# A hand-ordered opening of a wavelet, attention and mixture-of-experts tower, with the band weights moved to the scalar engine

## The chip, the core and the metric

The kernel runs on one core of a Trainium2 chip. A core has five engines that run their own instruction streams in order and meet only at semaphores: TensorE (PE in the profile, its weight loads PEld), VectorE (DVE), ScalarE (ACT), GpSimd (POOL) and SyncE (SP, which here only issues DMAs). The metric is the device time of one execution in microseconds (us), the median over plain runs; the profile comes from one further execution.

## The reference

Sixteen images of 256 x 256 go through three stages, each added to the one before:

1. A wavelet stage: a three-level Haar transform of each image; the coarsest coefficients are scaled by a sigmoid of one dot product, and the detail bands of each level by a softmax over three dot products; then the inverse transform gives `h`.
2. A splat attention: tokens of the normalised `h` get affinities to 16 centres, `exp(-0.5 * dist_sq / scale^2)` divided by their sum, are summed into the 16 states and read back; the result is added to `h`.
3. A transformer block on the normalised sum: 16-head attention, then a router that picks two of eight experts for each of 4096 tokens, the experts' two matrix products with a gelu between, and a weighted sum.

Cut to what the change touches:

```python
for _ in range(3):
    cur, h, v, d = _dwt2(cur); details.append((h, v, d))
aw = sigmoid(cur.reshape(B, -1) @ Wa + ba)
rec = cur * aw[:, :, None]
for (h, v, d), (Wd, bd) in zip(reversed(details), det_params):
    w = softmax(stack([h, v, d], 1).reshape(B, -1) @ Wd + bd)
    rec = _idwt2(rec, h * w[:, 0], v * w[:, 1], d * w[:, 2])
```

## The kernel before

An image lies in SBUF as 128 partitions x 4 blocks x 128 columns. One orthogonal 128 x 128 Haar matrix does all three levels at once, on the columns (`columns`) and then on the rows (`coefs`). The 128 columns of the coefficients fall into level groups of 64, 32, 16 and 16; a partition's own level and the group give the weight that a coefficient gets.

For each image the opening of the kernel does this:

- `columns(n)` and `coefs(n)` on PE, each followed by a copy out of PSUM on ACT (`column_in`, `coefs_in`).
- `dots(n)` on DVE: ten multiply-and-sum instructions, which give each partition's share of the ten logits.
- For a group of four images (`NB = 4`), `logits(b)` on PE sums over partitions, `band_logits(b)` on DVE adds the bias and subtracts the maximum, `band_exps(b)` on ACT takes the exponentials, and `band_weights(b)` on DVE makes the weight of each partition and column group, `bandw`.
- On POOL one instruction for each image multiplies the coefficients by `bandw`, spread over 8 column groups of 16 (L667).
- `rows_half(n)` on PE (4 matmuls, L1545), a copy on ACT (L756), `rows_whole(n)` on PE (1 matmul, L1552), a copy on ACT (L760): the inverse transform. Both results lie in one PSUM buffer each, so image n+1 follows image n in lockstep.

The later stages run in rounds, a software pipeline over the images. The function `image_round(i)` of each engine works on several images at once: `front_stats(i+5)`, `front_turned(i+4)`, `splat_products(i+4)`, the affinities, `splat_sums` and `splat_states` of image i+3, the projections `project_k` and `project_q` of i+2, the first scores and their maxima of i+1, the second scores, exponentials and context of i, and the tail of i-1 to i-3. Rounds -5 to -1 fill that pipeline, so in them most of the pieces are left out.

The order of all this is the order in which each engine's block is written. A list `DWT_REST` names the pieces for PE and ACT: images 5 to 15 in, then the inverses of four images, `logits` of the next group, one round, the inverses of the next four images, and so on; round -4 stands after the first four inverses, round -1 after the last four. DVE and POOL have the same sequence by hand. On DVE, `head_columns` (8 copies that reorder the query and key weights, L1066) stands ahead of `dots(0)`, and `product_constant` (a copy of a 256 x 256 product) behind `dots(3)`. SP issues the loads and stores of each round; the query and key parts are restacked by DMA (`stacks`), once `k_high`, `k_low`, `q_high` and `q_low` are done.

Round 0, the first round with second scores, begins on PE with the scores of L1669. From there on the work is the same for each image until the routing (about 640 us) and the experts (from about 690 us).

Of the kernel before, what the change touches and what calls it, by code (L numbers as in the profile page):

```python
# [44 lines left out]
GROUPS = ((0, 4), (4, 6), (6, 7), (7, 8))  # L45
# [66 lines left out]
def build(nc, ctx, a, out):  # L112
# [55 lines left out]
    pick8 = a1(80).rearrange("p (g b) -> p g b", g=8)  # L168
# [3 lines left out]
    picked = a1(NB * 80).rearrange("p (i g b) -> p i g b", i=NB, g=8)  # L172
    s3, r3 = (a1(NB * 3).rearrange("p (i l) -> p i l", i=NB) for _ in range(2))
    bandw = a1(B * 8).rearrange("p (i g) -> p i g", g=8)
# [224 lines left out]

    def inverses(lo, hi):  # L400

        order = [("half", lo)]
        for n in range(lo + 1, hi):
            order += [("half", n), ("whole", n - 1)]
        return order + [("whole", hi - 1)]


    DWT_REST = [("in", 5), ("in", 6), ("in", 7), ("in", 8), ("prep", 0), ("in", 9), ("in", 10), ("prep", 1), ("in", 11), ("in", 12), ("logits", 0)]
    DWT_REST += [("in", 13), ("in", 14), ("in", 15), ("last", 15)]
    DWT_REST += inverses(0, NB) + [("logits", 1), ("round", -4)]  # L410
    DWT_REST += inverses(NB, 2 * NB) + [("logits", 2), ("round", -3)]
    DWT_REST += inverses(2 * NB, 3 * NB) + [("logits", 3), ("round", -2)]
    DWT_REST += inverses(3 * NB, B)
    LATER_ROUNDS = range(-1, LAST_ROUND + 1)
# [107 lines left out]
    def _(pool):  # L522
# [188 lines left out]
    def _(act):  # L711
# [50 lines left out]
        turned_haar()  # L762
        column_in(0)
        column_in(1)
        coefs_in(0)
        column_in(2)
        coefs_in(1)
        vertical_maps()
        column_in(3)
        coefs_in(2)  # L770
        column_in(4)
        coefs_in(3)
        turned_maps()
        act.wait_ge(const_ld, 16 * 20)
        s.activation(affT[:, 1:2], affT[:, 0:1], ACT.Exp).then_inc(prep_act, 1)
        s.activation(turned_ctx[0:K, 0:256], zs, ACT.Square, accum_out=affT[:, 2:3]).then_inc(prep_act, 1)
# [152 lines left out]

        for kind, n in DWT_REST:  # L930
            if kind == "in":
                column_in(n)
                coefs_in(n - 1)
            elif kind == "last":
                coefs_in(n)
            elif kind == "logits":
                band_exps(n)
            elif kind == "half":
                rows_half(n)
            elif kind == "whole":  # L940
                rows_whole(n)
            elif kind == "round":
                image_round(n)
        for i in LATER_ROUNDS:
            image_round(i)
# [43 lines left out]
    def _(dve):  # L989
# [35 lines left out]
        for r, (lo, hi) in enumerate(GROUPS):  # L1025
            v.tensor_copy(pick8[:, lo:hi], pick10[:, r:r + 1].broadcast_to([P, hi - lo, 10]))
# [31 lines left out]
        coarse_maps()  # L1058

        dve.wait_ge(const_ld, 16 * 20)  # L1060
        for raw, w in ((wraw_q, wq), (wraw_k, wk_)):
            heads = raw.rearrange("p c (a o r d) -> p c o r d a", a=4, o=2, r=2)
            cols = w.rearrange("p c (o r d a) -> p c o r d a", o=2, r=2, d=DH)
            for o in range(2):
                for r in range(2):
                    last = v.tensor_copy(cols[:, :, o, r], heads[:, :, o, r])  # L1066
# [869 lines left out]
```

## Time and profile before

| | |
|---|---|
| Median of 3 runs | 1144.2 us (1143.69 to 1146.01) |
| Profiled execution | 1150.62 us, span 1148.6 us |
| PE busy, share of the span | 987.2 us, 86% |
| DVE | 715.1 us, 62% |
| ACT | 503.0 us, 44% |
| POOL | 538.9 us, 47% |
| Mean granted TensorE clock | 0.88 |
| Chain that ended last | PE 73%, DVE 13%, issue 5%, POOL 3%, ACT 3%, DMA 2% |

The profiled execution took 6.4 us more than the median of the plain runs. The page gives the busy time of each engine, the span in 40 slices of 28.7 us with a digit for each engine's busy share and for the granted TensorE clock, and the chain of work that ended last. The shares are means over stages with quite different limits: the opening up to about 177 us, the rounds up to about 640 us, the routing, and the experts. The trace can be asked for one stage alone, which is what the rows below do. A granted clock of 1.00 is 2.4 GHz and 0.50 is 1.2 GHz; a mean in between is a stretch with both.

### The profile page before, as it was taken

Reading aid. Unit: us, or ns where it says so; the run is one execution under the profiler, and the core shown is the slowest. Engines: PE = TensorE matmul, PEld = TensorE weight load, DVE = VectorE, ACT = ScalarE, POOL = GpSimd, SP = SyncE. Lnnn points to the kernel's source line nnn. Section 1 sums busy time; section 2 is a strip of 40 time slices with the busy share of each in tenths; the row PEclk is TensorE's granted clock in tenths of the full one; section 3 lists DMA queues with packets and bytes.
Section 4 is the critical chain, followed back from the end, with each engine's and each line's share of the span. In section 5 each row is a group of like instructions: output and inputs, shape, how many; then the busy total and the mean of one; then the engine's idle time right before and its main releaser. Section 6 shows DMA issues by size and latency. Waiting matters only on the chain.

```text
span 1148.6 us, 25238 instructions
## 1 busy us (share of the span) xinstructions
PE 987.2 (86%) x7915; PEld 721.1 (63%) x7916; DVE 715.1 (62%) x1853; ACT 503.0 (44%) x992; POOL 538.9 (47%) x640
## 2 busy tenths in 40 slices
PE   6966678999999999999885136999999999999995
PEld 4654445555555555555443124888888888888884
DVE  6975336877787888787763572555455455554552
ACT  3531335666666667675654123233332333323321
POOL 6121200144565566555558342555555555555543
PEclk9975678988898999898986557999999999999998
DMA  8000001223333333333423401232231321323320
GB/s 239 1 1 10 28 20 57 66 75 81 89 111 81 99 103 103 85 101 89 110 64 97 73 0 28 44 46 48 49 47 38 48 39 37 46 46 50 46 38 4
DMA packets 75869, 69.93 MB, mean 61 GB/s; under 512 B 22144, under 2 KB 68512, under 8 KB 75680
## 3 DMA queue, kind: packets, MB, share of 16 engines
q0 software_dynamic: 20240, 24.77, 13.6%
q1 hardware_dynamic: 54224, 43.64, 12.6%
q10 hardware_dynamic: 1344, 0.74, 0.2%
q8 instruction: 34, 0.56, 0.2%
q14 instruction: 27, 0.22, 0.1%
HBM read 35.00 MB, written 22.84 MB: 50 GB/s over the span
## 4 chain that ended last, share of the span: by engine, by line
PE 73%; DVE 13%; issue 5%; POOL 3%; ACT 3%; DMA 2%; SPq 0%; POOLq 0%; DVEq 0%; ACTq 0%
PE big L1893 18%; PE acc L1903 18%; PE big L1669 6%; PE acc L1728 5%; DVE work L1195 4%; PE py L1662 3%; PE py L1640 3%; PE acc L1640 2%; PE px L1610 2%; PE big L1545 2%; PE py L1740 2%; PE big L1552 2%; PE px L1618 2%; PE px L1602 1%; DMA expert_w<-in_x 1%
## 5 line engine op out<-in xcount | busy, mean ns | idle before, releaser
L970 ACT ACTIVATE work<-big,work 128x256 f32<-128x256 f32 x312 | 122.2, 476 | 278.7 <-DVE work L1437 237.0
L1893 PE MATMUL big<-work,expert_w 128*128 128x256 f16 x1872 | 216.8, 275 | 3.2 <-ACT work L963 2.1
L1903 PE MATMUL acc<-expert_w,work 128*128 x1872 | 212.4, 274 | 5.0 <-DVE work L1437 5.0
L1195 DVE TENSOR_REDUCE work<-big 128x4 f32<-128x1024 f32 x128 | 155.8, 1217 | 96.5 <-PE big L1669 96.3
L1893 PEld LDWEIGHTS big<-work,expert_w 128*128 x1872 | 183.2, 98 | 30.5 <-issue 3.6
L1903 PEld LDWEIGHTS acc<-expert_w,work 128*128 128x128 f16 x1872 | 182.2, 98 | 26.5 <-issue 5.2
L694 POOL DMA_INDIRECT out<-work,sidx x78 | 130.5, 1673 | 48.6 <-POOL sidx L691 33.6
L1669 PE MATMUL big<-work 64*128 64x256 f16 x1024 | 106.6, 296 | 20.1 <-DVE work L1195 15.5
L1458 DVE SCALAR_TENSOR_TENSOR work<-acc,work 128x256 f32<-128x256 f32 x78 | 34.2, 480 | 115.1 <-PE acc L1903 100.5
L686 POOL DMA_INDIRECT work<-m_rows,gidx x78 | 81.3, 1042 | 45.2 <-POOL gidx L683 33.3
L1437 DVE TENSOR_TENSOR work<-work 128x1024 bf16<-128x1024 f32 x78 | 95.6, 1226 | 2.7
L1669 PEld LDWEIGHTS big<-work 64*128 64x128 f16 x1024 | 31.3, 97 | 98.6 <-issue 65.4
L636 POOL TENSOR_TENSOR expert_w<-work,expert_w 128x512 bf16<-128x512 f32 x64 | 74.0, 1156 | 5.2
L596 POOL TENSOR_TENSOR work<-work,halfneg 128x4 f32<-128x4 f32 x16 | 16.1, 1009 | 121.9 <-DVE work L1183 121.9
L852 ACT ACTIVATE expert_w<-big 128x1024 f32<-128x1024 f32 x64 | 65.2, 1019 | 15.0 <-PE big L1669 14.3
L852 ACT ACTIVATE work<-big 128x1024 f32<-128x1024 f32 x64 | 65.1, 1017 | 9.8 <-PE big L1669 8.8
L631 POOL CAST expert_w<-work 128x512 f16<-128x512 f32 x64 | 39.0, 610 | 45.8 <-ACT work L857 28.9
L780 ACT ACTIVATE expert_w<-expert_w,work 128x256 f32<-128x256 f32 x96 | 52.1, 591 | 6.7 <-POOL work L598 4.2
L1435 DVE CAST work<-work 128x1024 f16<-128x1024 f32 x78 | 53.5, 686 | 0.0
L691 POOL COPY sidx<-dst_idx 128x2 uint32 (+1 forms) x39 | 15.4, 395 | 78.8 <-DVE work L1458 78.8
L667 POOL TENSOR_TENSOR expert_w<-expert_w 128x512 f32<-128x512 f32 x16 | 17.0, 1093 | 69.1 <-DVE expert_w L1110 69.1
L1443 DVE TENSOR_TENSOR work<-work 128x4 f32<-128x4 f32 x39 | 6.4, 165 | 67.8 <-PE py L1880 67.8
(319 smaller groups left out, 1702.4 us busy)
## 6 DMA issues: line engine op xcount, KB each, us to landing
work<-in_L_ffn_W SPq DMA_DIRECT2D x64, 256.0 KB, 2.8
work<-expert_w SPq DMA_DIRECT2D x96, 128.0 KB, 2.1
out<-expert_w SPq DMA_DIRECT2D x16, 256.0 KB, 2.2
out<-expert_w POOLq DMA_DIRECT2D x16, 256.0 KB, 5.0
m_rows<-work SPq DMA_DIRECT2D x16, 256.0 KB, 2.7
expert_w<-in_x SPq DMA_DIRECT2D x3, 1024.0 KB, 16.7
work<-m_rows,gidx POOLq DMA_INDIRECT x78, 2.9
out<-work,sidx POOLq DMA_INDIRECT x78, 3.9
```

Of the source, the lines that this page charges most:

```text
L636: g.tensor_tensor(lo[:, part_], raw, hi[:, part_], ALU.subtract).then_inc(w_lo.sem, 1)
L686: g.indirect_dma_start(xg[:, t, :].bitcast(U16), None, m_dram, bass.IndirectOffsetOnAxis(ap=gidx[:, t:t + 1], axis=0)).then_inc(x_in.sem, 16)
L694: g.indirect_dma_start(sums, bass.IndirectOffsetOnAxis(ap=sidx[:, t:t + 1], axis=0), ys[:, t, :], None, bounds_check=T - 1, oob_is_err=Fal ...
L852: s.activation(probs[u % 4].rearrange("p r c q -> p (r c q)"), big[:, 1, :], ACT.Exp, scale=float(DH) ** -0.5).then_inc(exp_done.sem, 1)
L970: last = s.activation(hf[:, f, :], big[:, half, k * TT:(k + 1) * TT], ACT.Gelu_apprx_tanh, bias=b1e[:, bass.ds(e * FC + f, 1)], scale=1.0 ...
L1195: v.tensor_reduce(mx[:, :, :, u].rearrange("p c r -> p r c"), big[:, 0, :].rearrange("p (r c k) -> p r c k", r=2, c=NS), AX.X, ALU.max, ne ...
L1437: v.tensor_tensor(h_lo[:, sl], hf[:, sl], h_hi[:, sl], ALU.subtract).then_inc(split_done.sem, 1)
L1640: last = t_.matmul(dst[:, o * 256:(o + 1) * 256], w[:, c, o * P:(o + 1) * P], hhT[i % 3][:, c, :], start=(c == 0), stop=(c == NC - 1))
L1669: last = t_.matmul(dst[:, r * 512 + c * 256:r * 512 + (c + 1) * 256], x[rows, s, c * P:(c + 1) * P], y[rows, s, :], start=True, stop=True)
L1728: last = t_.matmul(acc[32 * j:32 * j + 32, n, :], vext[:, c, h, :], probs[(2 * n + j // 2) % 4][:, j % 2, c, :], start=(c == 0), stop=(c = ...
L1893: last = t_.matmul(dst, w[:, bass.ds(e * (NC * F) + (c * F + f * P), P)], x[:, c, :], start=(n == 0 and c == 0), stop=(n == 2 and c == NC ...
L1903: last = t_.matmul(acc[:, 2 * t, :], x[:, f, t * P:(t + 1) * P], w[:, bass.ds(e * (FC * D) + f * D, D)], start=(f == 0 and n == 0), stop=( ...
```

## The change

Four things are changed.

1. The pieces of the wavelet stage, the inverses and the rounds -5 to -1 are no longer placed by `DWT_REST` and `image_round`. On PE, ACT and DVE their order is written out call by call, and pieces of several images and stages stand between each other. On PE, ACT and DVE the rounds then begin with round 0. POOL and SP keep `image_round` from round -5.
2. The band weights are applied by ACT (`bands_scaled`): four instructions for an image, for 64, 32, 16 and 16 columns of the four blocks, each with one column of `bandw` as its scale. The POOL instruction (L667) is gone. `bandw` has 4 columns for an image in place of 8, and `pick8` and its making are gone.
3. `head_columns` and `product_constant` on DVE stand behind `dots(6)`. `product_prep` on PE, on which `product_constant` waits, stands behind `coefs(15)`. `turned_maps` stands ahead of `columns(4)`.
4. Two waits are added on PE: `logits(b)` waits until `band_logits(b-1)` has read the PSUM buffer (`exp_in`), and `front_turned(i)` until `splat_states(i-1)` has been read (`z_ready`).

The diff, cut; of the three lists of calls a few lines stand:

```diff
-GROUPS = ((0, 4), (4, 6), (6, 7), (7, 8))
+GROUPS = ((0, 64), (64, 96), (96, 112), (112, 128))
...
-    DWT_REST += inverses(0, NB) + [("logits", 1), ("round", -4)]
-    DWT_REST += inverses(NB, 2 * NB) + [("logits", 2), ("round", -3)]
...
@@ GpSimd @@
-        for n in range(B):
-            if n and n % NB == 0:
-                image_round(FIRST_ROUND - 1 + n // NB)
-            pool.wait_ge(bandw_ready, n // NB + 1)
-            bands = xv(n).rearrange("p b (g c) -> p b g c", g=8)
-            g.tensor_tensor(bands, bands, bandw[:, n].unsqueeze(1).unsqueeze(3).broadcast_to([P, 4, 8, P // 8]), ALU.mult).then_inc(z_ready_w, 1)
-        for i in range(-2, LAST_ROUND + 1):
+        for i in range(FIRST_ROUND, LAST_ROUND + 1):
             image_round(i)
@@ ScalarE @@
+        def bands_scaled(n):
+            act.wait_ge(bandw_ready, n // NB + 1)
+            for g, (lo, hi) in enumerate(GROUPS):
+                last = s.activation(xv(n)[:, :, lo:hi], xv(n)[:, :, lo:hi], ACT.Copy, scale=bandw[:, n, g:g + 1])
+            last.then_inc(z_ready_w, 1)
...
+        coefs_in(14)
+        bands_scaled(0)
+        coefs_in(15)
+        bands_scaled(1)
+        rows_half(0)
+        bands_scaled(2)
+        rows_whole(0)
...
@@ VectorE @@
-            step(v.tensor_tensor(picked, w10.unsqueeze(2).broadcast_to([P, NB, 8, 10]), pick8.unsqueeze(1).broadcast_to([P, NB, 8, 10]), ALU.mult))
+            step(v.tensor_tensor(picked, w10.unsqueeze(2).broadcast_to([P, NB, 4, 10]), pick10.unsqueeze(1).broadcast_to([P, NB, 4, 10]), ALU.mult))
...
         dots(6)
+        head_columns()
+        product_constant()
         dots(7)
+        front_stats(0)
         dots(8)
         band_logits(1)
-        image_round(-5)
         dots(9)
         band_weights(1)
-        image_round(-4)
+        distances(0)
         dots(10)
+        affinities(0)
         dots(11)
...
@@ TensorE @@
             if b == 0:
                 pe.wait_ge(maps_ready, 1)
+            else:
+                pe.wait_ge(exp_in, b)
...
             t0_ready.wait(pe, i, 1)
+            z_ready.prior(pe, i, 1)
...
-        for i in LATER_ROUNDS:
+        for i in range(LAST_ROUND + 1):
             image_round(i)
```

PE behind `splat_sums(0)`, before. L1618 is `splat_states(0)`, L1588 `front_turned(1)`, L1602 `splat_products(1)`, L1628 `splat_output(0)`, L1545 a `rows_half` and L1552 a `rows_whole`:

```order
L1618 MATMUL px<-mats,work 16x256 x2
L1588 MATMUL px<-ident,expert_w 128x128 x4
L1602 MATMUL px<-cT,expert_w 128x16 x4
L1628 MATMUL px<-expert_w 128x256 x2
L1545 MATMUL big<-expert_w 128x128 x8
L1552 MATMUL big<-expert_w 128x512
```

The same place on PE now, by the line numbers of the changed kernel: L1713 `splat_states(0)`, L1658 a `rows_whole`, L1682 `front_turned(1)`, L1651 a `rows_half`, L1697 `splat_products(1)`, L1723 `splat_output(0)`:

```order
L1713 MATMUL px<-mats,work 16x256 x2
L1658 MATMUL big<-expert_w 128x512
L1682 MATMUL px<-ident,expert_w 128x128 x4
L1651 MATMUL big<-expert_w 128x128 x4
L1697 MATMUL px<-cT,expert_w 128x16 x4
L1658 MATMUL big<-expert_w 128x512
L1723 MATMUL px<-expert_w 128x256 x2
L1651 MATMUL big<-expert_w 128x128 x4
```

What stood as four pieces of one round in a row now has an inverse's piece between every two of them; before, the inverses of images 8 to 11 stood behind the whole round.

ACT from the copy of `splat_sums(0)`, before. L798 and L799 are that copy, L803 `splat_states(0)`, L780 `front_tokens(1)`, L790 `front_turned(1)`, L794 `affinities(1)`, L756 and L760 the copies of an inverse:

```order
L798 COPY work<-px 128x32
L799 COPY expert_w<-px 16x256
L803 COPY expert_w<-px 16x256
L780 ACTIVATE expert_w<-expert_w,work 128x256 x2
L790 COPY expert_w<-px 128x512
L794 ACTIVATE work<-work 128x32
L756 COPY expert_w<-big 128x512 x2
L760 COPY expert_w<-big 128x512
```

The same place on ACT now: L771 and L772 `splat_sums(0)`, L753 `front_tokens(1)`, L776 `splat_states(0)`, L744 and L740 the copies of an inverse, L728 and L729 `band_exps(2)`, L763 `front_turned(1)`, L735 `bands_scaled(8)`:

```order
L771 COPY work<-px 128x32
L772 COPY expert_w<-px 16x256
L753 ACTIVATE expert_w<-expert_w,work 128x256 x2
L776 COPY expert_w<-px 16x256
L744 COPY expert_w<-big 128x512
L728 ACTIVATE expert_w<-expert_w 128x4x9
L729 ACTIVATE expert_w<-expert_w 128x4
L763 COPY expert_w<-px 128x512
L740 COPY expert_w<-big 128x512
L735 ACTIVATE expert_w<-expert_w 128x4x64
L735 ACTIVATE expert_w<-expert_w 128x4x32
L735 ACTIVATE expert_w<-expert_w 128x4x16 x2
```

On ACT the exponentials of group 2 and the scaling of image 8 now stand between pieces of the attention of images 0 and 1; before, group 2's exponentials stood ahead of this place and no scaling stood on this engine.

## Rows read from the trace of the kernel before

**Rows 1.** The page's slices: busy tenths of PE, and the granted clock
```profile
PE   6966678999999999999885136999999999999995
PEclk9975678988898999898986557999999999999998
```

**Rows 2.** Stretches of the span: first row the columns
```profile
core 0: us, PE busy (x) PEld busy (x) DVE busy (x) ACT busy (x) POOL busy (x), PEclk, DMA share, GB/s
51.70:177.05 125.35, 85.45 (x378) 58.46 (x379) 68.97 (x350) 37.89 (x80) 25.25 (x39) 0.71 0.05 18
...
92.80:111.91 19.11, 14.80 (x48) 10.18 (x49) 8.23 (x50) 3.78 (x9) 3.17 (x6) 0.50 0.04 15
...
177.05:204.60 27.55, 24.67 (x181) 13.76 (x181) 17.66 (x42) 16.66 (x27) 2.44 (x6) 0.81 0.12 40
```

**Rows 3.** The timeline: start, us, what, idle before; scaling on POOL, inverse, round 0
```profile
50.44 4.65 POOL L667 TENSOR_TENSOR expert_w<-expert_w 128x512 f32<-128x512 f32 x4 [32.16 <-DVE expert_w L1110]
51.73 1.13 PE L1545 MATMUL big<-expert_w 128*128 128x128 f32 x8 [0.77 <-POOL expert_w L667]
...
123.03 3.11 POOL L667 TENSOR_TENSOR expert_w<-expert_w 128x512 f32<-128x512 f32 x3 [19.27 <-DVE expert_w L1110]
...
177.05 1.04 PE L1669 MATMUL big<-work 64*128 64x256 f16 x8
```

**Rows 4.** Stretches that hold one piece of DVE each, columns as in rows 2
```profile
24.90:26.91 2.01, 2.01 (x18) 1.77 (x17) 1.77 (x8) 1.13 (x3) 0.00 (x0) 1.00 0.68 183
41.42:44.00 2.58, 2.58 (x21) 2.10 (x19) 2.54 (x20) 1.76 (x3) 0.00 (x0) 1.00 0.03 6
50.27:56.24 5.97, 4.44 (x26) 2.91 (x25) 5.97 (x21) 2.72 (x5) 4.65 (x4) 1.00 0.00 0
44.70:45.66 0.96, 0.96 (x9) 0.96 (x9) 0.89 (x9) 0.00 (x0) 0.00 (x0) 1.00 0.00 0
48.12:50.27 2.15, 2.15 (x12) 1.37 (x11) 2.01 (x16) 1.39 (x3) 0.00 (x0) 1.00 0.00 0
63.73:64.94 1.21, 0.00 (x0) 0.00 (x0) 1.14 (x8) 0.33 (x2) 0.00 (x0) 0.77 0.00 0
102.77:103.41 0.64, 0.00 (x0) 0.00 (x0) 0.57 (x3) 0.00 (x0) 0.00 (x0) 0.50 0.00 0
156.02:156.82 0.80, 0.39 (x4) 0.11 (x4) 0.70 (x6) 0.00 (x0) 0.00 (x0) 1.00 0.00 0
157.87:159.22 1.35, 1.15 (x10) 0.41 (x9) 1.28 (x9) 0.44 (x2) 0.00 (x0) 1.00 0.00 0
105.63:106.35 0.72, 0.72 (x4) 0.72 (x5) 0.72 (x2) 0.00 (x0) 0.00 (x0) 0.50 0.00 0
```

**Rows 5.** Stretches that hold one piece of PE each, all at the full clock
```profile
53.62:54.59 0.97, 0.97 (x8) 0.97 (x9) 0.97 (x3) 0.00 (x0) 0.97 (x2) 1.00 0.00 0
54.59:55.52 0.93, 0.93 (x4) 0.22 (x3) 0.93 (x5) 0.59 (x1) 0.50 (x1) 1.00 0.00 0
43.04:44.52 1.48, 1.48 (x16) 1.48 (x14) 0.93 (x10) 0.58 (x1) 0.00 (x0) 1.00 0.00 0
194.05:195.97 1.92, 1.92 (x10) 1.44 (x9) 0.69 (x1) 1.32 (x3) 0.00 (x0) 1.00 0.03 9
189.82:190.41 0.59, 0.59 (x6) 0.42 (x5) 0.48 (x1) 0.59 (x2) 0.00 (x0) 1.00 0.00 0
198.21:199.20 0.99, 0.99 (x10) 0.96 (x8) 0.02 (x1) 0.88 (x1) 0.00 (x0) 1.00 0.71 240
156.88:158.17 1.29, 1.29 (x12) 1.07 (x14) 1.29 (x2) 0.00 (x0) 0.00 (x0) 1.00 0.00 0
190.41:190.80 0.39, 0.39 (x5) 0.11 (x4) 0.39 (x1) 0.39 (x2) 0.00 (x0) 1.00 0.00 0
```

**Rows 6.** Groups of ACT by line over the whole span: count, busy, mean ns, idle
```profile
L780 ACT ACTIVATE expert_w<-expert_w,work 128x256 f32<-128x256 f32 x96 | 52.1, 591 | 6.7 <-POOL work L598 4.2 <-POOL work L588 2.2
...
L954 ACT ACTIVATE work<-work 128x624 f16<-128x624 f16 x8 | 6.5, 815 | 30.7 <-DVE work L1409 30.7
```

More of the change, by code:

```diff
@@ L928, in image_round @@
                 affinities(n4)
[L930 to L943, printed above, removed]
-        for i in LATER_ROUNDS:
+        turned_haar()
@@ new lines, in _ @@
+        bands_scaled(8)
+        affinities(1)
+        rows_whole(6)
+        bands_scaled(9)
+        rows_half(8)
+        rows_whole(7)
+        bands_scaled(10)
+        rows_whole(8)
+        rows_half(9)
+        splat_sums(1)
+        attention_input(0)
+        front_tokens(2)
+        splat_states(1)
+        rows_whole(9)
+        turned_input(0)
+        residual_input(0)
+        front_turned(2)
+        band_exps(3)
+        rows_half(10)
+        bands_scaled(11)
+        k_high(0)
@@ new lines, in _ @@
+        rows_whole(10)
+        q_high(0)
+        rows_half(11)
+        bands_scaled(12)
+        affinities(2)
+        bands_scaled(13)
+        rows_whole(11)
+        rows_half(12)
+        bands_scaled(14)
+        splat_sums(2)
+        bands_scaled(15)
+        rows_half(13)
+        splat_states(2)
+        attention_input(1)
+        rows_whole(12)
+        rows_half(14)
+        turned_input(1)
+        front_tokens(3)
+        k_high(1)
+        maximum_rows(0, 0)
+        rows_whole(13)
@@ L1291, in _ @@
         dots(3)
-        product_constant()
         dots(4)
@@ new lines, in _ @@
+        columns(11)
+        coefs(10)
+        columns(12)
+        logits(0)
+        coefs(11)
+        columns(13)
+        coefs(12)
+        columns(14)
+        coefs(13)
+        columns(15)
+        coefs(14)
+        coefs(15)
+        product_prep()
+        rows_half(0)
+        rows_whole(0)
+        rows_half(1)
+        logits(1)
+        rows_whole(1)
+        rows_half(2)
+        rows_half(3)
+        rows_whole(2)
+        front_turned(0)
+        rows_whole(3)
+        splat_products(0)
@@ new lines, in _ @@
+        rows_half(4)
+        rows_whole(4)
+        rows_half(5)
+        splat_sums(0)
+        rows_half(6)
+        logits(2)
+        splat_states(0)
+        rows_whole(5)
+        front_turned(1)
+        rows_half(7)
+        splat_products(1)
+        rows_whole(6)
+        splat_output(0)
+        rows_half(8)
+        rows_whole(7)
+        rows_half(9)
+        rows_whole(8)
+        splat_sums(1)
+        rows_whole(9)
+        splat_states(1)
+        rows_half(10)
+        attention_input(0)
@@ new lines, in _ @@
+        logits(3)
+        front_turned(2)
+        project_k(0)
+        rows_whole(10)
+        project_q(0)
+        rows_half(11)
+        splat_products(2)
+        rows_whole(11)
+        splat_output(1)
+        rows_half(12)
+        first_scores(0, 0)
+        splat_sums(2)
+        rows_half(13)
+        first_scores(0, 1)
+        splat_states(2)
+        rows_whole(12)
+        first_scores(0, 2)
+        rows_half(14)
+        attention_input(1)
+        rows_whole(13)
+        rows_half(15)
```

221 lines of the change are left out of this document (151 added, 70 removed).

## The prediction

> **What bounds the kernel now.** I read the page's slices first [rows 1]. They show a hole: from the second slice on, to about 170 us, PE is busy 5 to 8 tenths and its granted clock is between 0.5 and 0.8, while the rounds behind it stand at 8 to 9. Every piece that the change moves lies in that hole or just ahead of it. The next view is the table of stretches [rows 2]. The stretch from the first inverse (51.73 us) to round 0 (177.05 us, both [rows 3]) is 125.35 us long, and no engine fills it: PE is busy 85.45 us, DVE 68.97, ACT 37.89 and POOL 25.25. Each waits for another most of the time, at a mean granted clock of 0.71. So this stage is bound by latency. Its pieces follow each other in blocks: four inverses, then a round with one or two images in it, then the next four. The timeline shows the hinges [rows 3]: POOL gets its four scalings of a group when `band_weights` ends (50.4 us for the first group, 123.0 for the last; there are four such rows), and before the last of them it sat idle 19.27 us. From 177.05 us on, the program of both kernels is the same round by round, and what comes later depends on the opening only through its start. What the change is worth is therefore the shift of round 0.
>
> **The change, part by part.** With in-order engines a stretch can't be shorter than the work of its fullest engine, nor than a chain of handovers. I price the pieces from rows without stalls and look for the engine that ends last in each part.
>
> *Up to the first band weights.* `head_columns` leaves the place ahead of `dots(0)`; its window is 2.01 us, 1.77 of it busy [rows 4]. `product_constant`, one 512-wide copy, leaves the place behind `dots(3)`; I price it as the 512-wide addition at 105.63 us, 0.72 [rows 4]. The two instructions on `pick8` have half the columns, so `band_weights`, 2.15 us before, is taken as 2.0 (an estimate). Against that `turned_constants` still waits for PE, which is hardly earlier. I take 1.9 us off and keep 0 and 2.9 (all of it) as ends: first weights at 48.5 us instead of 50.4.
>
> *From there to the last group's logits DVE is the fullest.* In its new order stand, behind the first weights: ten `dots` at 2.58 = 25.8; `head_columns` 1.8 and `product_constant` 0.7; `front_stats` of three images at 1.21 = 3.6; `band_logits` twice 0.96 = 1.9 and `band_weights` twice 2.0 = 4.0; `distances` twice 0.64 = 1.3 and `affinities` twice 0.80 = 1.6; `splat_residual` 0.72; `splat_stats` 1.35 [rows 4]. The sum is 42.8 us. With some 0.1 us at each of ten handovers it is about 43.5, and `dots(15)` ends at 92. In this sum `dots` has the price that it has while POOL is silent. While POOL scales, the same ten instructions take 5.97 us [rows 4], 3.4 more; that stretch of before goes with the POOL instruction. If ACT's scaling slowed DVE in the same way, sixteen scalings would cost 16 x 3.4 / 4 = 14 us; ACT's copies run through the cheap `dots` at 41.42 (1.76 us of ACT busy in 2.58), so I take nothing.
>
> *Then PE is the fullest.* From `logits(3)` to round 0 its new order has: `logits` 1.48; five `rows_half` at 0.97 = 4.9; six `rows_whole` at 0.93 = 5.6; four projections at 1.92 = 7.7; three turnings of 0.59 = 1.8; five small products (`splat_products` twice, `splat_output` twice, `splat_states`) at 0.99 = 5.0; `splat_sums` 1.29; eight scores at 0.39 = 3.1; the turned maxima 0.3 (an estimate from the turnings) [rows 5]. The sum is 31.2 us, and round 0 could begin at 92 + 31.2 + 1 for handovers = 124 us.
>
> *ACT is no longer idle.* A scaling is four instructions on 256, 128, 64 and 64 columns of a partition. No row has that shape. The ends are one instruction of 624 columns, 0.815 us (L954), and four times the 256-column one with a scale and a bias from memory, 4 x 0.591 = 2.36 us (L780) [rows 6]. I take 1.2, nearer to the lower end, because three of the four have half the columns or fewer. Sixteen are 19 us (13 to 38). With the 37.89 us that ACT was busy before [rows 2] that makes 57 of the some 74 us from 50 to 124. So ACT doesn't bound either part, but it stands near enough that an inverse's copy often finds a scaling or a token copy ahead of it. I add 2 us for that (0 to 12).
>
> *The clock.* The sums hold for 2.4 GHz. Round 0 of before has the same mix of pieces, PE is busy 24.67 of 27.55 us, and still the mean granted clock is 0.81 [rows 2]. If the part that PE fills runs at 0.81, its 31.2 us become 38.5. In the part that DVE fills, PE has slack; only two `logits` and their round trips stand on the path, 1 us more. Together 8 us. Ends: 0 (all at 1.00), and 16 if that part were granted 0.66.
> TensorE: Matmul & The Clock Gate, "A second HAM failure mode: psum-queue depth-cycling", in the Trainium skill says that a kernel whose TensorE idles often and briefly between groups of matmuls swings between the two clock levels and pays at each return. By that rule alone dense order does not bring the full clock back, which is the first rival below. The trace agrees for round 0 (0.81 at 24.67 of 27.55 us busy).
>
> *The added waits.* `logits(b)` waits for `band_logits(b-1)`, which ended two `dots` earlier. `front_turned(i)` waits for `splat_states(i-1)`; in rounds a later piece ahead of it, `attention_input`, already waits for that, so it costs nothing there. In the opening it stands behind `front_tokens(i)`, which ACT does just ahead of the state's copy: 0.5 us at most, three times, under the 2 us for ACT. Behind both waits the inverse's next half is queued on PE; nothing else is lost, since `rows_half` needs ACT too. SP and POOL keep their order; POOL's short scales for `front_stats` now start without scalings ahead of them.
>
> *The sum.* 92 + 31.2 + 1 + 8 + 2 = 134 us for the start of round 0, instead of 177.05: 43 us. The profiled execution took 1150.62 us for a span of 1148.6 and would take 1107.6. It stood 6.4 us above the median of the plain runs (1144.2); the shift is the same for both, so I forecast 1144.2 - 43 = 1101 us.
>
> **The rivals.**
>
> *The clock stays low (slower than forecast).* For: in 92.80 to 111.91 us the clock was 0.50 throughout although PE was busy 14.80 of the 19.11 us [rows 2], so a drop can last. Against: at 53 to 55 us the same inverses ran at 1.00 [rows 5]. If the mean of the stage stays at 0.71, as now, the 31.2 us become 44, the DVE part loses some 3 us to slow round trips, and ACT's queue takes 5: 92 + 3 + 44 + 1 + 5 = 145, a shift of 32 and 1112 us. With ACT at its upper bound as well it would be about 155 and 1122.
>
> *The clock stays full (faster than forecast).* The new stretch has no gap as long as the waits of before. Then round 0 begins at 124 to 126 us, 52 us earlier: 1092 us.
>
> *Nothing overlaps (slower than before).* Place: the heads of the ACT and DVE queues. In a fixed order each scaling waits at the head of ACT's queue for its group's weights, and behind it stand the copies that PE needs for other images; if every engine so waits for the next, the 125.35 us stay, and the scalings, which POOL did beside the rest, come on top on ACT: 16 x 1.2 to 2.36 = 19 to 38 us, less the 14 us that `dots` no longer loses. Round 0 would come at 49.8 + 125.35 + 5 to 24 = 180 to 199 us, 3 to 22 later: 1147 to 1166 us. It decides from the point where the interleaving recovers less than about 5 us of the waits. Against it: PE's idle time in that stretch is 125.35 - 85.45 = 40 us even at the low clock, and in the new order other images' pieces stand in those places.
>
> *The shift is given back in the rounds.* If loads or stores set the rounds' pace, an earlier start would only wait. Against: PE is busy 24.67 of 27.55 us in round 0 and the DMA share is 0.12 [rows 2]. It would be 1144 us.
>
> **How the numbers follow.** Forecast 0.58, clock low 0.23, clock full 0.13, nothing overlaps 0.03, given back 0.03. The forecast's own range is 1093 to 1109 (the ends of the first part, of ACT and half of the clock's). For 8 in 10 I go out to the full clock on one side and to the low clock with part of ACT's bound on the other: 1087 to 1121. A measurement of this kernel tells about 0.2%, 2.3 us, from no change. Faster by more: 0.94. Within: 0.03. Slower: 0.03.
>
> **What would show it.** In the changed kernel's trace: the scores of L1764, second to the first half-and-whole pairs, start round 0 at 124 to 145 us; the first scaling on ACT (L735) starts near 48.5 us and its four instructions take about 1.2 us together; the ten `dots` never take more than 3 us beside it; `dots(15)` ends near 92 us; from there PE is busy over 85% of the time; the mean granted clock from 92 us to round 0 is about 0.8. From round 0 to the end the trace is as long as before, 1148.6 - 177.05 = 971.6 us. The prediction is wrong if round 0 starts where I say and the rounds behind it are longer by more than 5 us, if DVE idles over 8 us between 48.5 us and `dots(15)`, or if a scaling takes over 2 us.

## The result and the profile after

The changed kernel took 1093.1 us (median of 4 runs, 1085.0 to 1098.1), beside 1145.1 us for the kernel before in the same series: a ratio of 0.953, 95% interval 0.946 to 0.960. The forecast was 1101 us with a range of 1087 to 1121. The range held the time, and the forecast was 8 us too high. The ratios here are taken over executions within 1.5% of the fastest of the same kernel; in the tables below the medians of the changed kernel's second timing and of e9 also hold one execution each beyond that (1098.4 and 1101.4 us).

The page of the changed kernel, whose profiled execution took 1092.18 us: the span, two lines of the slices (27.3 us each), and the chain's shares.

```profile
span 1090.4 us, 25288 instructions
...
PE   6999999999999999998851259999999999999994
...
PEclk9989898888899989998875569999999999999998
...
PE 73%; DVE 15%; issue 5%; POOL 2%; ACT 2%; DMA 1%; ACTq 1%; POOLq 0%; DVEq 0%
```

The hole of [rows 1], which there takes the third to the sixth slice (PE at 6 to 7, the clock at 5 to 7), is gone: from the second slice on, up to the routing, PE stands at 9 and the clock at 8 or 9. The chain's shares have hardly moved; as means over 1090 us they don't show a change in one stage.

The stretches of the changed kernel. Their bounds are its own hinges: the first scaling, `logits(3)` and round 0, then the first exponential of round 0, the first expert matmul and the end.

```profile
core 0: us, PE busy (x) PEld busy (x) DVE busy (x) ACT busy (x) POOL busy (x), PEclk, DMA share, GB/s
47.78:91.99 44.21, 39.61 (x206) 27.43 (x205) 39.55 (x292) 32.35 (x89) 5.94 (x14) 0.88 0.02 7
91.99:122.45 30.46, 30.13 (x183) 20.80 (x184) 21.53 (x69) 22.58 (x58) 3.67 (x10) 1.00 0.19 63
123.10:641.20 518.10, 424.08 (x3259) 246.37 (x3255) 377.27 (x847) 299.24 (x512) 262.86 (x324) 0.83 0.31 82
641.20:1090.40 449.20, 433.45 (x4048) 383.74 (x4048) 229.09 (x426) 142.20 (x351) 231.93 (x231) 0.98 0.26 41
```

In [rows 2] PE was busy 85.45 of 125.35 us before round 0, at a clock of 0.71. Now there are two stretches. In the first DVE was busy 39.55 of 44.21 us and PE 39.61, in part at the lower clock, so the row alone doesn't tell which of the two bounds it; the experiments with `dots` below do. In the second PE was busy 30.13 of 30.46 us at the full clock. The hinges in the timeline (start, us, engine, line, what ran, the idle time before it and its releaser), which answer to [rows 3]:

```profile
47.05 0.32 DVE L1184 TENSOR_REDUCE expert_w<-expert_w 128x16 f32<-128x160 f32 x1
...
47.78 1.28 ACT L735 ACTIVATE expert_w<-expert_w 128x256 f32<-128x256 f32 x4
...
49.77 1.05 PE L1651 MATMUL big<-expert_w 128*128 128x128 f32 x8
...
91.99 0.39 PE L1634 MATMUL acc<-expert_w 128*128 128x4 f32 x2 [0.43 <-DVE expert_w L1155]
...
122.45 1.04 PE L1764 MATMUL big<-work 64*128 64x256 f16 x8
```

The first weights end at 47.4 us and ACT scales the first image in 1.28 us. PE's queue reaches `logits(3)` (L1634) and waits there 0.43 us for `dots(15)` (L1155): the handover from the part that DVE bounds, as shown below, to the part that PE fills. Round 0 begins at 122.45 us instead of 177.05, 54.6 us earlier. Behind it the trace is 968.0 us long (1090.4 - 122.45); before it was 971.6.

### The profile page after: what moved, and what is told of

Its sections match the earlier page's. It is cut to its first block, busy times and chain, and to the rows that moved or that the text cites. A ratio compares the mean times of both kernels' runs of the same rounds, so it can differ in the third digit from the quotient of the medians.

```text
span 1090.4 us, 25288 instructions
## 1 busy us (share of the span) xinstructions
PE 965.6 (89%) x7915; PEld 707.4 (65%) x7916; DVE 704.7 (65%) x1849; ACT 519.7 (48%) x1056; POOL 521.3 (48%) x624
## 4 chain that ended last, share of the span: by engine, by line
PE 73%; DVE 15%; issue 5%; POOL 2%; ACT 2%; DMA 1%; ACTq 1%; POOLq 0%; DVEq 0%
PE big L2076 19%; PE acc L2086 19%; PE big L1764 6%; PE acc L1823 6%; DVE work L1269 4%; PE py L1757 3%; PE py L1735 3%; DVE work L1153 2%; PE acc L1735 2%; PE px L1705 2%; PE py L1835 2%; PE px L1713 1%; PE px L1697 1%; PE px L1682 1%; PE big L1658 1%
## 5 line engine op out<-in xcount | busy, mean ns | idle before, releaser
L1269 DVE TENSOR_REDUCE work<-big 128x4 f32<-128x1024 f32 x128 | 155.8, 1217 | 81.0 <-PE big L1764 80.8
L2076 PEld LDWEIGHTS big<-work,expert_w 128*128 x1872 | 183.0, 98 | 30.5 <-issue 3.6
L671 POOL DMA_INDIRECT out<-work,sidx x78 | 130.8, 1676 | 48.6 <-POOL sidx L668 33.6
L1764 PE MATMUL big<-work 64*128 64x256 f16 x1024 | 106.3, 295 | 17.3 <-DVE work L1269 12.7
L1562 DVE SCALAR_TENSOR_TENSOR work<-acc,work 128x256 f32<-128x256 f32 x78 | 34.2, 480 | 115.5 <-PE acc L2086 100.9
L663 POOL DMA_INDIRECT work<-m_rows,gidx x78 | 80.7, 1034 | 45.1 <-POOL gidx L660 33.3
L1764 PEld LDWEIGHTS big<-work 64*128 64x128 f16 x1024 | 31.3, 97 | 95.3 <-issue 64.1
L569 POOL TENSOR_TENSOR work<-work,halfneg 128x2 f32<-128x2 f32 x16 | 17.5, 1096 | 81.5 <-DVE work L1222 77.0
L753 ACT ACTIVATE expert_w<-expert_w,work 128x256 f32<-128x256 f32 x96 | 52.0, 592 | 3.8 <-POOL work L571 1.8
L668 POOL COPY sidx<-dst_idx 128x2 uint32 (+1 forms) x39 | 15.4, 395 | 79.3 <-DVE work L1562 79.3
```

The costliest lines, as they stand in the source:

```text
L663: g.indirect_dma_start(xg[:, t, :].bitcast(U16), None, m_dram, bass.IndirectOffsetOnAxis(ap=gidx[:, t:t + 1], axis=0)).then_inc(x_in.sem, 16)
L671: g.indirect_dma_start(sums, bass.IndirectOffsetOnAxis(ap=sidx[:, t:t + 1], axis=0), ys[:, t, :], None, bounds_check=T - 1, oob_is_err=Fal ...
L1269: v.tensor_reduce(mx[:, :, :, u].rearrange("p c r -> p r c"), big[:, 0, :].rearrange("p (r c k) -> p r c k", r=2, c=NS), AX.X, ALU.max, ne ...
L1764: last = t_.matmul(dst[:, r * 512 + c * 256:r * 512 + (c + 1) * 256], x[rows, s, c * P:(c + 1) * P], y[rows, s, :], start=True, stop=True)
L2076: last = t_.matmul(dst, w[:, bass.ds(e * (NC * F) + (c * F + f * P), P)], x[:, c, :], start=(n == 0 and c == 0), stop=(n == 2 and c == NC ...
```

## The experiments

The kernels are compared by four points of their traces: the starts of the last instruction of `dots(0)` and of `dots(15)`, of the first exponential of round 0 (0.65 us behind its first scores in the changed kernel), and of the first expert matmul. All in us; the last column is the time of one execution, or a median where one is named.

| kernel | dots(0) | dots(15) | first exponential | first expert | rounds: expert - exponential | time |
|---|---|---|---|---|---|---|
| before | 30.3 | 111.2 | 177.7 | 699.0 | 521.3 | 1150.6 |
| changed | 27.5 | 91.7 | 123.1 | 641.2 | 518.1 | 1092.2 |
| changed, again | 27.5 | 89.9 | 121.8 | 630.0 | 508.2 | 1081.4 (median 1092.4) |
| e1 new order, scaling on POOL | 26.9 | 102.3 | 134.7 | 658.5 | 523.8 | 1110.2 |
| e2 old order, scaling on ACT | 29.7 | 113.5 | 179.0 | 696.6 | 517.6 | 1148.1 |
| e3 `head_columns` ahead of `dots(0)` | 28.6 | 89.2 | 120.3 | 640.3 | 520.0 | 1091.8 |
| e4 more work in `dots` | 29.4 | 99.3 | 132.0 | 640.5 | 508.5 | 1091.6 |
| e4 less work in `dots` | 27.6 | 82.2 | 115.5 | 630.4 | 514.9 | 1082.5 |
| e5 scaling in eight pieces | 30.1 | 94.9 | 128.5 | 648.6 | 520.1 | 1100.1 |
| e6 two images projected twice | 28.5 | 91.4 | 130.2 | 648.4 | 518.2 | 1100.3 |

Two warnings. The same opening ran in four profiled executions, the changed kernel's two and two of a later kernel (e8): its first exponential came at 121.8 to 124.9 us, and its two parts took 62.4 to 64.2 us from `dots(0)` to `dots(15)` and 31.4 to 33.4 from there to the exponential, so a shift of 2 us in a part, or 3 in all, tells nothing. And the same rounds took 508 and 518 us: a comparison of totals says little about the opening, and the points are read instead.

### Which half of the change carries the gain

e1 keeps the new order and gives the scaling back to POOL; e2 keeps the old order and moves only the scaling to ACT.

In e1 the calls of `bands_scaled(n)` on ACT are taken out, `bandw` has 8 columns again, and POOL gets one call for each group, between its small instructions of the rounds that fill the pipeline:

```diff
+        def bands_scaled(b):
+            pool.wait_ge(bandw_ready, b + 1)
+            for n in range(NB * b, NB * b + NB):
+                bands = xv(n).rearrange("p b (g c) -> p b g c", g=8)
+                g.tensor_tensor(bands, bands, bandw[:, n].unsqueeze(1).unsqueeze(3).broadcast_to([P, 4, 8, P // 8]), ALU.mult).then_inc(z_ready_w, 1)
```

In e2 the instruction of L667 goes from the kernel before, and ACT's copies of the inverse get the new function `bands_scaled` ahead of them:

```diff
             elif kind == "half":
+                if n % NB == 0:
+                    bands_scaled(n)
+                if n % NB < NB - 1:
+                    bands_scaled(n + 1)
                 rows_half(n)
```

> The new order with the scaling back on POOL (one instruction of 8 groups for an image, as before). If the order carries the gain (theory), the scalings slow the dots of groups 0 to 2 again by about 3.4 us a group, POOL's four in a row start the inverses of a group later, and ACT is relieved by 16 x 1.27 us that it did not need: round 0 some 8 to 16 us later than in the changed kernel, at 130 to 139 us, some 1101 to 1109 us in all. If the gain came mostly from freeing POOL's shared path (rival), round 0 comes 25 us or more later, at 148 us or more. If ACT's queue bounds the opening (rival), round 0 comes earlier than 122 us.

> The order of before, with the scaling as four ACT instructions for an image, one image ahead of its inverse. If the order carries the gain: dots are cheap again (up to 10 us less), but each group's first inverse waits for one scaling and each later one has a scaling in its lockstep (16 x 1.27 us at most on the path): round 0 between 168 and 182 us, 1136 to 1150 us in all. If freeing POOL's path carries it: round 0 at 150 us or earlier.

The order carries most of it. With the scaling back on POOL, round 0 begins 11.6 us later than in the changed kernel (134.7 against 123.1) and still 43 us earlier than before; its total, 1110.2 us, is 1 us above what was expected. The loss sits in the DVE part: from `dots(0)` to `dots(15)` 75.4 us instead of 64.2. The timeline of e1 shows it, POOL's row of four scalings first and then, from another answer, what DVE does beside it (L1148 is the product and sum of `dots`; the short rows between, which read the sum, are left out):

```profile
47.02 4.65 POOL L650 TENSOR_TENSOR expert_w<-expert_w 128x512 f32<-128x512 f32 x4 [28.74 <-DVE expert_w L1179]
...
46.85 0.42 DVE L1148 CUSTOM_DVE_ANT_1 work<-expert_w 128x256 f32<-128x256 f32 x1
...
47.19 1.28 DVE L1148 CUSTOM_DVE_ANT_1 work<-expert_w 128x256 f32<-128x256 f32 x1
...
48.40 1.27 DVE L1148 CUSTOM_DVE_ANT_1 work<-expert_w 128x256 f32<-128x256 f32 x1
...
49.61 1.14 DVE L1148 CUSTOM_DVE_ANT_1 work<-expert_w 128x128 f32<-128x128 f32 x1
...
50.68 1.14 DVE L1148 CUSTOM_DVE_ANT_1 work<-expert_w 128x128 f32<-128x128 f32 x1
...
51.75 0.28 DVE L1148 CUSTOM_DVE_ANT_1 work<-expert_w 128x128 f32<-128x128 f32 x1
```

While POOL runs its four instructions (4.65 / 4 = 1.16 us each), exactly four of DVE's take 1.14 to 1.28 us, whatever their width; as soon as POOL is done, the 128-wide one takes 0.28 again. One scaling goes by for each DVE instruction, as if the two engines took turns. Over the ten `dots` of that part the multiply-and-sums of 256 and 128 columns took a mean of 536 and 356 ns (30 and 60 of them) where the changed kernel has 420 and 286; that makes 7.7 us of the 11.2, and where the rest arises is not shown. The Trainium skill, SBUF — State Buffer, "SBUF: two separate sides", states such a rule: a GpSimd instruction that reads SBUF and a VectorE instruction with two inputs in SBUF take one pair of ports as a lock, each for its whole instruction, and ScalarE has ports of its own. Both halves agree here. Beside ACT's scaling in the changed kernel the same instruction runs undisturbed:

```profile
47.63 0.42 DVE L1153 CUSTOM_DVE_ANT_1 work<-expert_w 128x256 f32<-128x256 f32 x1
...
47.97 0.42 DVE L1153 CUSTOM_DVE_ANT_1 work<-expert_w 128x256 f32<-128x256 f32 x1
...
48.32 0.29 DVE L1153 CUSTOM_DVE_ANT_1 work<-expert_w 128x128 f32<-128x128 f32 x1
```

e2 gained nothing: its first exponential came at 179.0 us, 1.3 later than before. Its stretches show that the move alone sped up nothing here, with columns as in [rows 2]:

```profile
51.70:179.00 127.30, 87.03 (x386) 59.47 (x386) 57.59 (x339) 55.36 (x143) 9.12 (x24) 0.73 0.05 18
113.50:179.00 65.50, 47.43 (x220) 30.97 (x218) 23.86 (x86) 27.73 (x68) 4.90 (x12) 0.79 0.09 29
```

DVE's busy time has fallen from the 68.97 us of [rows 2] to 57.59, and no time came back: DVE was busy less than half of that stretch and did not bound it. The 11.6 us of the move were there only in the new order.

### Is DVE the bound up to dots(15)?

Three kernels: more work on DVE, less work, and `head_columns` taken out of the stretch.

More work, two instructions of 0.35 and 0.21 us in ten images, 5.6 us:

```diff
+            if n >= 6:
+                for o, (lo, hi, at_) in enumerate(((0, 64, 1600), (64, 96, 1856))):
+                    v.tensor_tensor_reduce(junk[:, at_:at_ + 4 * (hi - lo)].rearrange("p (b c) -> p b c", b=4), xv(n)[:, :, lo:hi], maps[:, o, :, lo:hi],
+                                           1.0, 0.0, ALU.mult, ALU.add, more[:, 2 * n + o:2 * n + o + 1])
```

Less work, three instructions of 0.35 us in ten images, 10.4 us:

```diff
                 for o in range(3):
+                    if n >= 6 and k == 0:
+                        continue
```

e3, `head_columns` back ahead of `dots(0)`:

```diff
+        head_columns()
         dots(0)
...
-        head_columns()
         product_constant()
```

The sums of the first kernel's extra instructions are not used; the second leaves the three widest of the ten logits' sums out for images 6 to 15.

> The changed kernel with two more multiply-and-sum instructions (256 and 128 columns, results unused) in the dots of images 6 to 15: ten times 0.35 + 0.21 = 5.6 us more on DVE between 48 and 92 us. If DVE bounds that part: dots(15) ends at 97.2 us and round 0 starts at 128 us, 5.6 us later. If ACT's queue and the handovers bound it: under 2 us later.

> The changed kernel without the three widest of the ten multiply-and-sum instructions in the dots of images 6 to 15 (their logits are wrong): ten times 3 x 0.35 = 10.4 us less on DVE between 48 and 92 us. If DVE alone bounded that part, round 0 would start at 112 us. PE was busy 39.6 of 43.8 us there, so I expect the next bound soon: 4 to 7 us earlier, round 0 at 115 to 118 us. If ACT's queue bounds it: under 2 us earlier.

> The changed kernel with head_columns back ahead of dots(0). It takes 1.73 us out of DVE's work behind the first weights, and DVE sat idle 1.49 us ahead of turned_constants, so its start ahead of dots(0) costs little. If DVE bounds: dots(15) ends 1.4 us earlier than in the changed kernel against the end of the image loads, round 0 too, about 1 to 1.5 us. If it does not bound there: no difference. Too small for the total time, which varies by several us from run to run in the rounds.

From `dots(0)` to `dots(15)` the changed kernel took 64.2 us. With 5.6 us more work it took 69.9, with 10.4 us less 54.6: 5.7 us more and 9.6 less, and 7.5 and 7.8 against the fastest of the four executions above. So the stretch follows DVE's work. For the first exponential I had expected 4 to 7 us, since PE with 39.61 of 44.21 us busy seemed close behind; it came 7.6 us earlier (115.5 against 123.1), as PE ran this part at the full clock. The stretch in the kernel with less work:

```profile
47.00:82.30 35.30, 32.53 (x191) 23.30 (x190) 30.19 (x234) 30.11 (x85) 5.39 (x14) 1.00 0.03 10
```

At the full clock PE's work in this part took about 32.5 us, so the 39.61 us of the changed kernel, at 0.88, were not what bound it. Behind `dots(15)` both kernels need the same time to the first exponential as the changed one, 32.7 and 33.3 us beside 31.4 to 33.4. e3 reached the first exponential at 120.3 us, 1.5 to 4.6 earlier than the four executions of the changed opening, and took 60.6 us to `dots(15)`; e9 below, with the same move, took 60.1. Two executions tell the sign and not the size. e3's total, 1091.8, didn't move.

The totals would have misled. "More" starts round 0 8.9 us later (1.9 of them arise ahead of `dots(0)`) and yet ends at the same 1091.6 us, because its rounds took 508.5 us, at a granted clock of 0.85 against 0.83.

### Is PE the bound behind it, and has ACT room?

e6, the query and key projections of images 0 and 1 done twice:

```diff
-            for o in range(NC):
+            for again in range(2 if i < 2 else 1):
+              for o in range(NC):
```

e5, a scaling in eight instructions:

```diff
-                last = s.activation(xv(n)[:, :, lo:hi], xv(n)[:, :, lo:hi], ACT.Copy, scale=bandw[:, n, g:g + 1])
+                for h in range(2):
+                    last = s.activation(xv(n)[:, 2 * h:2 * h + 2, lo:hi], xv(n)[:, 2 * h:2 * h + 2, lo:hi], ACT.Copy, scale=bandw[:, n, g:g + 1])
```

> The changed kernel with the projections of images 0 and 1 computed twice into the same place: 4 x 1.92 = 7.7 us more on PE, all behind logits(3). If PE at the full clock bounds the part from dots(15) to round 0 (31.4 us in the changed kernel): that part grows by 7 to 8 us, at a granted clock of 1.00. If handovers or ACT bound it: by under 3 us. If the dense order only just keeps the clock: over 8 us.

> The changed kernel with each scaling cut into 8 instructions (two blocks each) in place of 4: ACT's cost for an image rises from 1.27 to some 2.2 us, 16 x 0.9 = 15 us more ACT work in the opening. If DVE and then PE bound it, ACT takes this in its idle time: round 0 up to 6 us later, counted from dots(0). If ACT's queue bounds it: 12 us or more later. This is also the ACT bound of the prediction (2.36 us for a scaling), which was priced at 12 us.

e6 adds four projections, 4 x 1.92 = 7.7 us of PE work by [rows 5], and the way from `dots(15)` to the first exponential grew from 31.4 to 38.8 us, by 7.4 (5.4 beside the slowest of the four executions). So PE sets this part. Its stretch in e6:

```profile
91.00:130.00 39.00, 38.67 (x232) 28.49 (x232) 22.29 (x78) 24.37 (x62) 3.67 (x10) 1.00 0.15 49
```

More dense work, and the clock stays at 1.00. e5 doubles the number of ACT's scaling instructions; its two parts:

```profile
48.00:95.00 47.00, 39.00 (x207) 27.10 (x206) 41.78 (x310) 40.04 (x133) 5.94 (x14) 0.93 0.02 7
95.00:128.50 33.50, 32.31 (x202) 22.27 (x201) 21.93 (x72) 26.89 (x80) 3.67 (x10) 1.00 0.17 57
```

ACT is busy 12 us longer in them than in the changed kernel (40.04 + 26.89 against 32.35 + 22.58). From `dots(0)` to `dots(15)` it grew by 0.6 us (64.8), from there to the exponential by 2.2 (33.6), hardly more than the same code varies. ACT is not a bound even then.

### The rounds: a clock that falls at a gap

With the opening settled, I looked at the granted clock of the rounds, 0.82 before and 0.83 after. That mean takes in the last 98 us ahead of the experts, where the last rounds run out and PE is busy for a third of the time. The changed kernel's rounds in these two parts:

```profile
123.10:542.90 419.80, 391.90 (x3047) 224.65 (x3044) 327.74 (x736) 276.05 (x477) 211.39 (x272) 0.89 0.32 88
542.90:641.20 98.30, 32.18 (x215) 21.72 (x211) 49.53 (x111) 23.19 (x36) 51.47 (x53) 0.58 0.26 55
```

So the place to look is the first 420 us, at 0.89. The timeline of PE in the changed kernel shows one round's turning point (L1764 are the scores, four matmuls in 0.39 us at the full clock):

```profile
147.90 0.39 PE L1764 MATMUL big<-work 64*128 64x256 f16 x4
149.91 0.61 PE L1764 MATMUL big<-work 64*128 64x256 f16 x4 [1.61 <-DVE work L1269]
...
150.75 0.61 PE L1764 MATMUL big<-work 64*128 64x256 f16 x4
```

PE waits 1.61 us for DVE's maximum (L1269), and the same four matmuls behind the gap take 0.61 us. The next kernel puts three matmuls into that place, once a round. Their result is not used; they write a part of PSUM that is free then.

```diff
+            if is_image(n1):
+                k_lo.wait(pe, n1, 1)
+                for _ in range(3):
+                    t_.matmul(acc[:, 3, :], wq[:, 0, 0:P], wv[:, 0, :], start=True, stop=True)
             first(0)
```

e9 has four of them and `head_columns` as in e3. e10 has the three of e8 in the kernel before. The changed kernel and e8 were each timed a second time.

> The changed kernel with three dense matmuls (128 x 128 weights, 256 columns, f32, 0.48 us each at the full clock, results unused) on PE ahead of the first scores of every round, where PE sits idle for some 1.6 us while DVE takes a maximum. Theory: the clock falls there because the end of a round is thin work (64-row scores, 32-column context, 16-column products) and then a gap; in the opening the dense pieces of the inverse keep it at 1.00. Then the half-clock stretch of 4 to 9 us in nearly each round goes away, mean clock in the rounds from 0.89 to 0.95 or more, and 1 to 3 us a round are saved: 1055 to 1080 us. Rival (the clock in the rounds has another cause): clock unchanged and the filler costs 0 to 1.4 us a round: 1093 to 1115 us.

> The changed kernel once more, beside the next two. Theory (the opening is the same in each run, the rounds vary with where the granted clock falls): first exponential of round 0 at 121 to 126 us, from there to the experts between 508 and 524 us as in the runs so far; 1085 to 1098 us. Rival (the opening varies): the first exponential more than 5 us away.

> The changed kernel with head_columns ahead of dots(0) and four dense matmuls, results unused, ahead of the first scores of rounds 0 to 14. With three of them the clock still fell in some rounds (at about 199 and 230 us). Theory: the fourth closes some of these, and head_columns brings the opening 1.5 to 2.8 us: 1071 to 1079 us. Rival (three fill the gap, a fourth only adds PE work): 15 x 0.48 = 7 us more than with three, 1081 to 1087 us.

> The kernel before with the three dense matmuls of the filler in its rounds 0 to 14. If the rounds' loss is independent of the opening (theory): 8 to 15 us less than before, 1129 to 1137 us, with round 0 still at about 177 us and a mean clock of 0.93 or more from there to the last values. Rival (the filler helps only behind the dense opening): within 3 us of before.

> The changed kernel with three unused dense 128x128x256 matmuls ahead of each round's gap, timed again. If the fillers are worth what one series showed, the median is 1080 to 1084 us and the ratio to the kernel before 0.943 to 0.950, with the rounds at a granted clock near 0.90 and 505 to 510 us from the first exponential to the first expert matmul. If that series only met favourable executions, the median comes out where the changed kernel's own does, 1090 to 1093 us (ratio 0.953 to 0.957).

| kernel | rounds, us | clock in them | median us | single runs | ratio to before, 95% |
|---|---|---|---|---|---|
| changed | 518.1 | 0.83 | 1093.1 | 1085.0 to 1098.1 | 0.953 [0.946, 0.960] |
| changed, again | 508.2 | 0.85 | 1092.4 | 1081.4 to 1098.4 | 0.957 [0.954, 0.961] |
| e8, three matmuls | 505.1 | 0.90 | 1080.6 | 1080.5 to 1081.3 | 0.946 [0.942, 0.950] |
| e8, again | 504.9 | 0.90 | 1081.0 | 1080.5 to 1083.0 | 0.945 [0.943, 0.947] |
| e9, four, `head_columns` first | 509.8 | 0.90 | 1090.4 | 1081.1 to 1101.4 | 0.957 [0.952, 0.963] |
| e10, before with three | 505.2 | 0.90 | 1137.1 | 1131.9 to 1141.0 | 0.995 [0.993, 0.998] |

Rounds and clock are those of the one profiled execution, which in the changed kernel's second timing, in e9 and in e10 was the fastest of all; they don't stand for the median beside them.

e8 is the best version, 1.0 to 1.1% below the changed kernel's medians in two series, and its time hardly varies. The repeat answers to the first of its two expectations. In its trace the gap is filled (L1872 are the added matmuls; a matmul of f32 counts as two):

```profile
149.58 0.39 PE L1764 MATMUL big<-work 64*128 64x256 f16 x4
149.91 1.56 PE L1872 MATMUL acc<-mats 128*128 128x256 f32 x6
151.59 0.40 PE L1764 MATMUL big<-work 64*128 64x256 f16 x4
```

The added matmuls take 1.56 us, just the length of the gap, and the scores behind them stay at 0.39 and 0.40. The two parts of the rounds in e8, and then all of them:

```profile
123.40:530.20 406.80, 380.37 (x3131) 225.66 (x3132) 331.73 (x736) 274.59 (x476) 210.59 (x271) 0.97 0.33 91
530.20:628.50 98.30, 33.24 (x220) 22.24 (x218) 49.63 (x111) 23.20 (x36) 52.44 (x54) 0.59 0.27 54
123.40:628.50 505.10, 413.61 (x3349) 247.90 (x3349) 381.36 (x847) 297.80 (x512) 263.02 (x324) 0.90 0.32 84
```

PE has 90 more matmuls in its records than in the changed kernel (x3259), the added ones of 15 rounds (15 x 6), and is busy 10.5 us less (424.08). The part ahead of the last 98 us took 13 us less than in the changed kernel's first execution, and 3 less than in its second (410 us at 0.92). So the clock rose as expected, to 0.97, and the time gained far less than the 1 to 3 us a round that I had named: the median of 1080.6 us lies just outside the expected 1055 to 1080. The added matmuls themselves hold PE for some 23 us (15 x 1.56, an estimate). The best execution of the changed kernel, 1081.4 us, comes near e8's: what the added matmuls do is to make every execution of this kernel that short. Two results didn't fit. e10 has e8's short rounds in its profiled execution and gained 5 us in the median where I had expected 8 to 15, perhaps since the kernel before also has executions as short as 1135 us in that series; its single runs, 1131.9 to 1141.0, are not steady either. And e9 lies with the changed kernel, from 1081 to 1101 us: its one profiled execution has e8's clock, and two changes at once don't tell which of them brought the spread back. What makes the rounds of one kernel steady and of another not is open. So is which side of e8's change raised the clock: the matmuls took an idle time away and added dense work in one, and no run does the one without the other.

## Why the prediction came out as it did

By its own steps:

| step | said | measured |
|---|---|---|
| first weights | 48.5 us | 47.4 |
| a scaling on ACT | 1.2 us | 1.27 to 1.28 |
| a `dots` beside it | 2.58, never above 3 | 2.54 (52.23 to 54.77 us) |
| end of `dots(15)` | 92 | 91.9 |
| PE's work and handovers behind it | 31.2 + 1 | 30.5 |
| clock in that part, and its cost | 0.81, +8 us | 1.00, 0 |
| ACT's queue | +2 (0 to 12) | about 0 |
| start of round 0 | 134 (124 to 145) | 122.45 |
| from there to the end | 971.6 | 968.0 |

The mechanism held: the handovers went, DVE became the bound and then PE, and the sum of rows without stalls gave both parts to about 2 us. That the DVE part ended within 0.1 us of 92 is luck, as three errors cancelled: it began 1.1 us earlier, its pieces took some 41.3 us (47.4 to 91.9 without the waits) where 42.8 were summed, and it waited 3.3 us where 0.7 were allowed. The waits of DVE in 47.8 to 91.6 us by line (total us, times, longest):

```profile
DVE work L1228 <- PE px L1697: 2.9, 1, 2.9
DVE expert_w L1175 <- ACT expert_w L729: 0.4, 1, 0.4
```

They are 3.3 of DVE's 4.7 us of idle time (44.21 - 39.55); the rest lies in short gaps between its instructions. The longer one is for a small product of PE (L1697) that `distances` needs; it ends at 66.6 us, just behind the longer of two stretches in which PE was at the lower clock.

The term that failed is the clock. I took round 0's 0.81 for the dense part since its pieces are alike and PE is about as busy. The changed kernel's stretches at its two levels:

```profile
57.00:64.00 7.00, 6.23 (x22) 4.55 (x21) 6.46 (x58) 3.11 (x8) 0.81 (x3) 0.52 0.00 1
...
74.00:78.00 4.00, 4.00 (x13) 1.91 (x13) 3.93 (x33) 1.45 (x3) 1.67 (x4) 0.57 0.01 2
...
92.00:122.00 30.00, 29.67 (x181) 20.79 (x182) 21.53 (x69) 22.47 (x58) 3.67 (x10) 1.00 0.19 64
122.50:132.00 9.50, 8.99 (x41) 5.23 (x40) 5.03 (x15) 3.75 (x6) 1.21 (x2) 0.50 0.09 28
```

In the DVE part the clock fell twice to 1.2 GHz, and that cost DVE no more than the 2.9 us of its wait. In the part that depends on PE it stood at 2.4 GHz for 30 us, in which PE idled 0.33 us. Round 0 of before was a poor model: 24.67 of 27.55 us busy is 2.9 us idle, and idle time of that sort is what the dense order lacks. e6 (1.00 with 38.67 of 39.00 busy) and e2's sparse stretch (0.79 with 47.43 of 65.5) side with this. The rival with the full clock, at 0.13, gave 1092 us and round 0 at 124 to 126; that is the case that happened, and its chance was set too low. The start of round 0 lies just outside the 124 to 145 us that were to show the forecast. The rule the forecast weighed (in the Trainium skill, TensorE: Matmul & The Clock Gate, "A second HAM failure mode: psum-queue depth-cycling") ties the swings to short frequent idles. I read it as speaking for a low clock, but the part had no such idles left, and read so it speaks for the full one; e8, where filling the gap raised the rounds' clock from 0.89 to 0.97, is in line with that, though it added dense work as well. The fall at 122.5 us is not: it came behind 30 us in which PE was busy 29.67. In the changed kernel's second execution the clock stood at 1.00 through the first 4 us of round 0, with PE busy 2.95 of them, and then fell for some 3.4 us. So idle time as the cause is likely and not shown, and it doesn't explain every fall.

ACT's term was too large as well. Its 2 us were an allowance without a place, and its bound of 12 too wide: in e5 ACT had 12 us more work and 2.8 us came through at most. The rounds behind are 3.6 us shorter, inside the 5 us; by the spread of the same kernel, 508 to 518 us, this is not an effect of the change. That the forecast missed by only 8 us is in part luck too. Between the profiled executions it said 1107.6 us and the trace took 1092.18, 15.4 less, nearly all of it 11.5 from the start of round 0 and 3.6 from behind it. The medians differ less because the profiled execution of the kernel before lay 6.4 us above the median that the forecast went by, and that of the changed kernel 0.9 below its own.

The other rivals fell: nothing was given back, and the queue heads cost nothing, since PE was idle about 5 us (4.60 + 0.33) from the first scaling to round 0, in place of 40.

## What to carry to other kernels

An order written by hand is worth what the fullest engine of each stretch leaves idle: price the pieces from rows without stalls, sum them for each engine, and find where the bound passes from one to the next; that gave both parts to 2 us. Moving work off an engine was worth nothing where handovers were the bound (e2) and 11.6 us where that engine was the bound (e1), so ask for it after the reorder and not before. Don't take the clock of a stretch with gaps for a dense one, and look at short gaps on PE in a long loop: some unused matmuls in one gap of 1.6 us a round brought 12 us in this kernel's median, and only 5 in the kernel before (e10).

## What the runs showed of the hardware

- POOL's scaling and DVE's `dots` ran as if by turns: 1.14 to 1.28 us for a DVE instruction of 0.28 or 0.42, beside POOL's 1.16. Beside ACT's scaling it stayed at 0.28 and 0.42.
- The same kernel's rounds took 508 and 518 us with the same instructions, at a granted clock of 0.85 and 0.83.
- More PE work made the rounds shorter: with three added matmuls in each, a clock of 0.90 and 505 us. Ahead of the last 98 us PE was busy 380.4 us, the added matmuls included, in 407 us at 0.97, beside 379.7 in 410 us at 0.92.
- The clock fell once almost without a gap: at 122.5 us, behind 30 us with 0.33 us of idle time, to 0.50 for 9.5 us.
